# Five-stage transformer kernel on one core: GpSimd forms half of each feed-forward product, head 0 is copied by pairs, TensorE gets filler matmuls

## Chip, cores and metric

The kernel runs as one program on one core of a Trainium2 chip. The metric is the device time of one execution in microseconds (us). All five stages of the computation are in that one program.

## What is computed

The input x has 2 x 1024 tokens of 128 channels, float32: 2048 tokens, 16 tiles of 128. Six residual steps follow, cut here to what matters:

```python
x = x + 0.5 * ffn_fp4(layernorm(x), w_gate, w_up, w_down)      # 128 -> 352 -> 128
x = x + delta_attention(layernorm(x), ...)                     # 16 heads of 8, recurrent state
x = x + 0.5 * ffn_fp4(layernorm(x), w_gate, w_up, w_down)
x = x + 0.5 * mixture(layernorm(x), ...)                       # 8 experts, top 1, and a shared one
x = x + causal_attention(layernorm(x), Wqkv, ...)              # 16 heads of 8, softmax
x = x + 0.5 * mixture(layernorm(x), ...)

def ffn_fp4(x, w_gate, w_up, w_down):
    gate = fp4_linear(x, w_gate)
    y = fp4_linear(x, w_up)
    h = jax.nn.silu(gate) * y
    return fp4_linear(h, w_down)

def fp4_linear(x, w):          # both sides rounded to a grid of 4-bit floats, in blocks of 16
    return jnp.einsum('bsk,nk->bsn', fp4_quant_dequant(x), fp4_quant_dequant(w))
```

The product `silu(gate) * y` of the third group of lines is the one that the change divides between two engines.

## The kernel before

The six steps are stages that run one after another, with a barrier between them; the engines inside a stage run their own programs and wait for each other on semaphores. x stays in SBUF throughout. By the trace the first feed-forward lies at 0 to 88 us, the linear ("delta") attention at 88 to 358, the second feed-forward at 358 to 430, the first mixture at 430 to 521, the causal attention at 522 to 776, the second mixture at 776 to 870.

**Feed-forward (`fp4_ffn`, called twice; names end in `_f` in the trace).** Tokens are treated in 8 pairs of tiles, and x is quantised in groups of four tiles. For a pair, TensorE (`gate_up`, L425) forms gate and up of both tiles, 8 matmul records of 128x352, into the PSUM tile `gu`; ScalarE (`gate`, L511) takes silu of both gates in one instruction into `silu`; VectorE (`quantise_h`, L344) multiplies it by up, straight from PSUM, into `h`, and then quantises h in steps of `Quant.on_vector`: the block maximum (L193), small steps on it, the scaling (L196), two scalar steps on the exponent (L197, L198), and a rounding step with two SBUF inputs (L200; for the last pair it is done in halves, L203 and L204, with the subtraction L205). GpSimd does the rest: a subtraction (`on_gpsimd_round`, L208) and a multiplication by the block's scale (`on_gpsimd_scale`, L211), which gives `hq`. TensorE turns hq into columns (`turn_h`, L434), ScalarE copies them out (`hidden_columns`, L520), TensorE adds the residual and projects down (`residual` L441, `project` L448), ScalarE copies the result back into x. x itself is quantised by the same steps on 512 columns, turned (`turn_x`, L414) and copied (`columns`, L506). `s_h` tells that h of a pair is formed; `gate_up`, `gate` and the rest of `quantise_h` wait for it. There is one buffer of `silu` and one of `h`.

TensorE's order in a feed-forward is turn_x(0), gate_up(0), turn_x(1), turn_x(2), gate_up(1), and then for each pair j: gate_up(j+2), turn_h(j), perhaps one more turn_x, residual(j), project(j).

**`keep_busy` (L106)** puts filler matmuls with the identity into a PSUM place that nobody reads. One call with width 512 shows as two records of 128x512 in the trace. Such fillers stand at several places already, among them 9 calls ahead of the second feed-forward, 5 at the end of the first mixture and 2 at the start of the causal attention.

**Causal attention (`causal_attention`, names end in `_c`).** The projections q and k are split into bf16 parts. VectorE's steps L2250 form the last, low part, and each raises `s_lo`. The parts of head 0 go by `first_head` straight from SBUF (`parts`, the trace says PT) into QA and KA by small DMAs, 12 on SyncE's queue for K and 12 on ScalarE's for Q; those of the other heads go by way of DRAM: eight stores (`qk_parts_dram<-PT`) on SyncE's queue stand behind the first batch of `first_head`, then `all_stored`, then `gather`. TensorE forms V (L2379), waits for head 0's parts, and forms scores (`max_item`, L2402) whose maxima VectorE takes (L2277), nine to a head.

```python
def first_head(eng, m, b):
    eng.wait_ge(s_lo, 4 * b + m + 3)
    o = HALFP * b
    for slot in ORDER[m]:
        eng.dma_start((QA, KA)[m][o:o + DH, 0, :], parts[0:P:HEADS, m, slot, b * SEQ:(b + 1) * SEQ]).then_inc(s_gat[0], 16)
        o += DH
```

**Mixture (`moe_ffn`, names end in `_m`, called twice).** TensorE routes the tokens, forms the shared expert's products (L1618 and others), and counts tokens to slots of 128 rows (`token_numbers`). GpSimd gathers the rows of 46 slots by indirect DMAs (L1578), TensorE runs the experts slot by slot, and GpSimd scatters 46 results (L1583).

## Time and profile before

| | us |
|---|---|
| three runs | 870.09, 871.11, 876.17 |
| their median | 871.11 |
| the profiled execution, whole | 871.86 |
| its span in the trace | 870.1 |

Busy time of the engines in that span: TensorE's matmuls 740.1 us (85%), weight loads 486.1 (56%, beside the matmuls), VectorE 664.9 (76%), ScalarE 387.8 (45%), GpSimd 382.1 (44%). The mean granted TensorE clock is 0.958 of full speed.

The page also cuts the span into 40 slices of 21.75 us. A digit is the busy share in tenths (9 is 90% or more); PEclk is the granted clock in tenths:

```text
PE   0678999899999999758989967599999999798993
DVE  7889889999987889898863348698999999166332
ACT  5224760111215721313453524067888888835351
POOL 3455016787775140254317736233333333302773
PEclk9999999999999999999999989579999999998997
```

The first four slices are the first feed-forward, slices 17 to 20 the second, 21 to 24 the first mixture, 25 to 36 the causal attention, 37 to 40 the second mixture. The clock stands below 9 at slices 24, 26 and 27, around the start of the causal attention, and at 37 and 40 in the last stage.

How to read a group of rows further down: in a timeline, a row is a run of like instructions with its start, its duration from the first start to the last end, and in brackets the idle time of that engine ahead of it and what ended it. DVE is VectorE, ACT ScalarE, POOL GpSimd, SPq SyncE's DMA queue. xN is the number of records.

### The profile page before, as it was taken

The numbers are of one execution on the slowest core, as the hardware profiler recorded it, in microseconds if no ns is written. First come the engines' busy times: TensorE is split into PE (matmuls) and PEld (weight loads), VectorE is DVE, ScalarE is ACT, GpSimd is POOL, SyncE is SP. The second block draws the span as 40 slices with busy tenths as digits, with TensorE's granted clock in tenths as the row PEclk, the third lists the DMA queues.
The fourth block names the chain that finished last, engine by engine and source line by source line (L and its number), as shares of the span: only waits on it lengthen the run. The fifth ranks groups of instructions, "written<-read, shape, count | busy, mean of one in ns | idle before, by whom it ended". The sixth has DMA issues, their size and how long they took to land. (4 is left out here: it accounts for less than half of the span.)

```text
span 870.1 us, 16486 instructions
## 1 busy us (share of the span) xinstructions
PE 740.1 (85%) x6067; PEld 486.1 (56%) x6067; DVE 664.9 (76%) x1167; ACT 387.8 (45%) x701; POOL 382.1 (44%) x551
## 2 busy tenths in 40 slices
PE   0678999899999999758989967599999999798993
PEld 0456457788887988436655634234444444365561
DVE  7889889999987889898863348698999999166332
ACT  5224760111215721313453524067888888835351
POOL 3455016787775140254317736233333333302773
PEclk9999999999999999999999989579999999998997
DMA  3000000000000000410012223584000000002224
GB/s 89 0 1 1 1 1 1 1 2 1 2 1 1 2 1 1 146 35 1 2 55 54 53 76 117 162 145 82 11 8 8 11 9 10 9 5 60 52 56 118
DMA packets 33396, 30.28 MB, mean 35 GB/s; under 512 B 6598, under 2 KB 27654, under 8 KB 33318
## 3 DMA queue, kind: packets, MB, share of 16 engines
q1 hardware_dynamic: 29294, 22.19, 10.3%
q0 software_dynamic: 2944, 6.04, 3.0%
q10 hardware_dynamic: 1080, 1.00, 0.5%
q8 instruction: 50, 0.82, 0.4%
q14 instruction: 28, 0.23, 0.1%
HBM read 16.89 MB, written 10.35 MB: 31 GB/s over the span
## 5 line engine op out<-in xcount | busy, mean ns | idle before, releaser
L2277 DVE TENSOR_REDUCE blockmax<-c_bank 128x8 f32<-128x1024 f32 x144 | 173.2, 1220 | 21.9 <-PE c_bank L2409 17.7
L2338 ACT ACTIVATE PT<-c_bank 128x1024 f32<-128x1024 f32 x144 | 146.9, 1027 | 37.1 <-PE c_bank L2431 34.8
L2445 PE MATMUL c_bank<-PT,V 128*9 128x256 f32 (+1 forms) x1408 | 86.8, 344 | 3.7 <-ACT OT L2330 2.6
L2402 PE MATMUL c_bank<-KA,QA 48*128 48x128 bf16 (+3 forms) x608 | 60.6, 284 | 23.9 <-ACT PT L2338 8.6
L2227 POOL TENSOR_SCALAR_AFFINE_SELECT PT<-PT 128x256 f32<-128x256 f32 x128 | 49.2, 408 | 70.2 <-ACT PT L2338 70.0
L1038 PE MATMUL sums<-prod,ident 128*128 128x128 f32 x512 | 64.9, 281 | 6.0 <-DVE prod L1112 5.0
L1038 PEld LDWEIGHTS sums<-prod,ident 128*128 128x128 f32 x512 | 59.6, 191 | 14.4 <-DVE prod L1112 14.3
L425 PE MATMUL gu_f<-gu_wT,xqT_f 128*128 128x352 f32 x128 | 48.9, 530 | 12.8 <-DVE h_f L344 10.4
L2431 PE MATMUL c_bank<-QA,KA 51*128 51x128 bf16 (+3 forms) x480 | 57.1, 301 | 1.0 <-DVE blockmax L2277 0.7
L1866 DVE TENSOR_TENSOR r_h_m<-r_silu_m,m_bank_m 128x256 f32<-128x256 f32 x46 | 19.4, 421 | 49.9 <-ACT r_silu_m L1764 49.9
L975 POOL TENSOR_TENSOR decayed<-decayed,outer 128x512 f32<-128x512 f32 x32 | 40.7, 1272 | 29.7 <-DVE outer L1131 29.7
L1578 POOL DMA_INDIRECT rows_m<-scaled_rows,source_m x46 | 43.8, 951 | 21.4 <-issue 13.4
L1583 POOL DMA_INDIRECT routed_results<-results_m,target_m x46 | 44.7, 971 | 16.6 <-issue 9.8
L2402 PEld LDWEIGHTS c_bank<-KA,QA 48*128 48x128 bf16 x608 | 21.8, 97 | 48.3 <-issue 21.9
L1652 PE MATMUL m_bank_m<-m_gu,rowsT_m 128*128 x92 | 47.4, 600 | 0.1
L208 POOL TENSOR_TENSOR q_yh_f<-q_yh_f,q_magich_f 128x704 f32<-128x704 f32 (+1 forms) x16 | 25.8, 1612 | 46.4 <-DVE q_yh_f L200 42.3
L1004 ACT COPY s<-sums 128x64 f32<-128x64 f32 x32 | 6.8, 213 | 82.3 <-DVE wt L1128 82.3
L511 ACT ACTIVATE silu_f<-gu_f 128x704 f32<-128x704 f32 x16 | 12.1, 758 | 70.1 <-PE gu_f L425 70.1
L425 PEld LDWEIGHTS gu_f<-gu_wT,xqT_f 128*128 128x128 f32 x128 | 26.4, 218 | 28.9 <-issue 17.6
L2445 PEld LDWEIGHTS c_bank<-PT,V 128*9 128x9 f32 x1408 | 29.0, 89 | 21.5 <-ACT PT L2338 5.5
L1112 DVE TENSOR_TENSOR prod<-hist,keys 128x1024 f32<-128x1024 f32 x30 | 36.6, 1221 | 5.7 <-PE keys L1030 3.0
L2431 PEld LDWEIGHTS c_bank<-QA,KA 51*128 51x128 bf16 x480 | 15.6, 94 | 44.4 <-issue 27.5
(388 smaller groups left out, 1757.2 us busy)
## 6 DMA issues: line engine op xcount, KB each, us to landing
scaled_rows<-xs_m SPq DMA_DIRECT2D x8, 256.0 KB, 2.2
back_m<-routed_results SPq DMA_DIRECT2D x8, 256.0 KB, 3.7
qk_parts_dram<-PT SPq DMA_DIRECT2D x8, 256.0 KB, 2.6
qk_parts_dram<-PT SPq DMA_DIRECT2D x4, 384.0 KB, 3.4
QA<-qk_parts_dram SPq DMA_DIRECT2D x6, 256.0 KB, 4.6
KA<-qk_parts_dram SPq DMA_DIRECT2D x6, 256.0 KB, 6.5
m_gu<-in_rt_gate SPq DMA_DIRECT2D x1, 1024.0 KB, 7.1
m_gu<-in_rt_up SPq DMA_DIRECT2D x1, 1024.0 KB, 9.7
```

The source lines that it names most:

```text
L425: ins = nc.tensor.matmul(gu[:, s, m, 0:FF], xt, k.gu_wT[:, m * FF:(m + 1) * FF], start=True, stop=True)
L975: nc.gpsimd.tensor_tensor(decayed[:, kind], decayed[:, kind], outer1[:, kind], ALU.add).then_inc(s_added[kind], 1)
L1038: ins = nc.tensor.matmul(sums[:, kind, 0], k.ident[:, :], prod[:, kind, e // HALF, :, e % HALF, :], start=(e == 0), stop=(e == DH - 1))
L1578: nc.gpsimd.indirect_dma_start(out=rows[:, j, :], out_offset=None, in_=rows_dram[:, :], in_offset=bass.IndirectOffsetOnAxis(ap=source[:, j ...
L1583: nc.gpsimd.indirect_dma_start(out=result_dram[:, :], out_offset=bass.IndirectOffsetOnAxis(ap=target[:, j:j + 1], axis=0), in_=results[:, ...
L1652: nc.tensor.matmul(gu[:, j % 2, :], rowsT[:, j % 2, :], moe.gu[:, bass.ds(owner[j], 1), :], start=True, stop=True).then_inc(s_gu, 1)
L2227: ins = nc.gpsimd.affine_select(out=diag, in_=diag, compare_op=ALU.is_ge, fill=0.0, base=0, pattern=[[0, BATCH], [1, P]], channel_multipli ...
L2277: nc.vector.tensor_reduce(blockmax[:, h % 2, :, HALFQ * n:HALFQ * (n + 1)], slot_of((1, m)).rearrange("p b (n c) -> p b n c", c=P), AX.X, ...
L2338: nc.scalar.activation(PT[:, u % PRING, :, :], slot_of((0, u)), ACT.Exp, scale=SCALE).then_inc(s_pt, 1)
L2402: ins = nc.tensor.matmul(out[:, b, n * P:end * P], QA[at, h, PLACE[i] * P:(PLACE[i] + 1) * P], KA[at, h, spot * P:(spot + end - n) * P], s ...
L2431: ins = nc.tensor.matmul(out[:, b, o:o + n], KA[at, h, PLACE[j] * P:(PLACE[j] + 1) * P], q, start=True, stop=True)
L2445: ins = nc.tensor.matmul(O[32 * g:32 * g + DH + 1, f * P:f * P + n], V[:, b, j, h, :], PT[:, u % PRING, b, o:o + n], start=(a % len(VALUES ...
```

## The change

1. **Half of the product goes to GpSimd.** `silu` and `h` get two buffers each, and there is a new tile `up`. `gate_up` raises `s_gu` after each of its two tiles. ScalarE takes silu of tile 0, copies its up from PSUM into `up`, and takes silu of tile 1 once the second tile is there. GpSimd forms h of tile 0 from silu and `up` (`form_h`), 352 columns, both inputs in SBUF; VectorE forms h of tile 1 (128x352) and waits for both before it quantises. In GpSimd's program form_h(g-1) stands behind finish_x(g), and form_h(j+2) behind finish_h(j). TensorE's gate_up waits for the copy of up (`s_up`) for its first tile and for `s_silu` and `s_h` for its second.
2. **Order.** gate_up(1) stands ahead of turn_x(2), and so does gate(1) ahead of columns(2) on ScalarE.
3. **Fillers** (`keep_busy`): 5 behind the preparation of the weights in the first feed-forward; 2 ahead of gate_up(1), gate_up(2) and gate_up(3) in both; 1 in the projections of the linear attention and 4 of half width at its end; in the mixtures 1 ahead of the token numbers, 3 of half width among them and 1 behind; 4, 4 and 3 in place of 5 at the end of the first mixture, with waits for the stores and for `s_added` between; in the causal attention 3 in place of 2 at the start, 8 behind the V projections (behind a wait for `s_rest`, RING + 1), and one of half width behind each maximum of the items ahead of the first score.
4. **Head 0 by pairs.** `first_head` moves two slots by one DMA, by the table PAIRED: six DMAs in place of twelve on each queue, each with twice the rows.

The diff, with context cut:

```diff
@@ -301,8 +301,9 @@
         xq = k.sb(f"xq{tag}", [P, 2, XTILES * D], ctx=ctx)
-        silu = k.sb(f"silu{tag}", [P, 2, FF], ctx=ctx)
-        h = k.sb(f"h{tag}", [P, 2, FF], ctx=ctx)
+        silu = k.sb(f"silu{tag}", [P, 2, 2, FF], ctx=ctx)
+        up = k.sb(f"up{tag}", [P, 2, FF], ctx=ctx)
+        h = k.sb(f"h{tag}", [P, 2, 2, FF], ctx=ctx)
         hq = k.sb(f"hq{tag}", [P, 2, FF], ctx=ctx)
...
@@ -340,11 +341,12 @@
                 def quantise_h(j):
-                    dve.wait_ge(s_silu, j + 1)
-                    nc.vector.tensor_tensor(h[:, :, :], silu[:, :, :], gu[:, :, 1, 0:FF], ALU.mult).then_inc(s_h, 1)
+                    dve.wait_ge(s_silu, 2 * j + 2)
+                    nc.vector.tensor_tensor(h[:, j % 2, 1, :], silu[:, j % 2, 1, :], gu[:, 1, 1, 0:FF], ALU.mult).then_inc(s_h, 1)
                     dve.wait_ge(s_h, j + 1)
+                    dve.wait_ge(s_h0, j + 1)
                     wait(dve, s_hq, j - 1)
-                    qh.on_vector(chh, h[:, :, :].rearrange("p s c -> p (s c)"), j % 2, s_hy, j == LAST)
+                    qh.on_vector(chh, h[:, j % 2].rearrange("p s c -> p (s c)"), j % 2, s_hy, j == LAST)
 
@@ -381,6 +383,13 @@
 
+                def form_h(j):
+                    pool.wait_ge(s_silu, 2 * j + 1)
+                    pool.wait_ge(s_up, j + 1)
+                    if j >= 2:
+                        pool.wait_ge(s_hdve, Quant.LINKS * (j - 2) + Quant.SCALED)
+                    nc.gpsimd.tensor_tensor(h[:, j % 2, 0, :], silu[:, j % 2, 0, :], up[:, j % 2, :], ALU.mult).then_inc(s_h0, 1)
+
                 def finish_h(j):
@@ -394,8 +403,12 @@
                     finish_x(g)
+                    if g >= 1:
+                        form_h(g - 1)
                 for j in range(LAST):
                     finish_h(j)
+                    if j + 2 < PAIRS:
+                        form_h(j + 2)
                     if j in XAFTER:
@@ -416,14 +429,17 @@
                     pe.wait_ge(s_xqT, j // 2 + 1)
-                    wait(pe, s_h, j)
+                    wait(pe, s_up, j)
                     for s in range(2):
                         xt = xqT[:, (2 * j + s) * P:(2 * j + s + 1) * P]
+                        if s == 1:
+                            wait(pe, s_silu, 2 * j)
+                            wait(pe, s_h, j)
                         for m in range(2):
...
                             ins = nc.tensor.matmul(gu[:, s, m, 0:FF], xt, k.gu_wT[:, m * FF:(m + 1) * FF], start=True, stop=True)
-                    ins.then_inc(s_gu, 1)
+                        ins.then_inc(s_gu, 1)
 
@@ -470,6 +486,7 @@
                     prepare.on_tensor(pe)
+                    keep_busy(k, y[:, 0, :], 5)
                 else:
@@ -478,9 +495,12 @@
                 turn_x(1, 0)
+                keep_busy(k, y[:, 0, :], 2)
+                gate_up(1)
                 turn_x(2, 0)
-                gate_up(1)
                 for j in range(PAIRS):
+                    if j < 2:
+                        keep_busy(k, (y, tp)[j][:, 0, :], 2)
                     if j + 2 < PAIRS:
@@ -506,9 +526,13 @@
                 def gate(j):
-                    act.wait_ge(s_gu, j + 1)
-                    wait(act, s_h, j)
-                    nc.scalar.activation(silu[:, :, :], gu[:, :, 0, 0:FF], ACT.Silu).then_inc(s_silu, 1)
+                    act.wait_ge(s_gu, 2 * j + 1)
+                    wait(act, s_h0, j - 1)
+                    nc.scalar.activation(silu[:, j % 2, 0, :], gu[:, 0, 0, 0:FF], ACT.Silu).then_inc(s_silu, 1)
+                    nc.scalar.copy(up[:, j % 2, :], gu[:, 0, 1, 0:FF]).then_inc(s_up, 1)
+                    act.wait_ge(s_gu, 2 * j + 2)
+                    wait(act, s_h, j - 1)
+                    nc.scalar.activation(silu[:, j % 2, 1, :], gu[:, 1, 0, 0:FF], ACT.Silu).then_inc(s_silu, 1)
 
@@ -532,8 +556,8 @@
                 columns(1)
+                gate(1)
                 columns(2)
-                gate(1)
                 for j in range(LAST):
@@ -762,6 +786,7 @@
                 turn(1)
+                keep_busy(k, ps[:, 3, :], 1)
                 project(0)
@@ -1399,6 +1424,7 @@
                 project(NB - 1)
+                keep_busy(k, ps[:, ORDER[0], 0].rearrange("p q n -> p (q n)"), 4, BANK // 2)
 
@@ -1607,12 +1633,16 @@
                 def token_numbers():
+                    keep_busy(k, shared_y[:, 1, :], 1)
                     pe.wait_ge(s_number, 2)
                     for t in range(TILES):
+                        if t % GROUP == 0 and t > 0:
+                            keep_busy(k, shared_y[:, 1, :], 1, BANK // 2)
                         pe.wait_ge(s_lane, t // GROUP + 1)
...
                     ins.then_inc(s_found, 1)
+                    keep_busy(k, shared_y[:, 1, :], 1)
 
@@ -1713,8 +1743,11 @@
                 if out is None:
+                    keep_busy(k, gu[:, 0, :], 4)
                     pe.wait_ge(s_stored, 16 * SLOTS)
-                    keep_busy(k, gu[:, 0, :], 5)
+                    keep_busy(k, gu[:, 0, :], 4)
+                    pe.wait_ge(s_added, 1)
+                    keep_busy(k, gu[:, 0, :], 3)
 
@@ -1883,8 +1916,7 @@
 GATHERED = (((0, 2), (0, 4)), ((2, 4), (0, 4)))
-ROWS = [[slot for first, end in ranges for slot in range(first, end)] for ranges in STORED]
-ORDER = [[rows[n] for first, end in ranges for n in range(first, end)] for rows, ranges in zip(ROWS, GATHERED)]
+PAIRED = ((slice(1, 3), slice(0, 1), slice(1, 2)), (slice(0, 1), slice(0, 3, 2), slice(1, 3)))
 PRODUCTS = 6
@@ -2089,10 +2121,10 @@
             eng.wait_ge(s_lo, 4 * b + m + 3)
-            o = HALFP * b
-            for slot in ORDER[m]:
-                eng.dma_start((QA, KA)[m][o:o + DH, 0, :], parts[0:P:HEADS, m, slot, b * SEQ:(b + 1) * SEQ]).then_inc(s_gat[0], 16)
-                o += DH
+            for n, slots in enumerate(PAIRED[m]):
+                o = HALFP * b + 2 * DH * n
+                eng.dma_start((QA, KA)[m][o:o + 2 * DH, 0, :], parts[0:P:HEADS, m, slots, b * SEQ:(b + 1) * SEQ].to_broadcast(
+                    [DH, 2, SEQ])).then_inc(s_gat[0], 16)
 
@@ -2367,7 +2399,7 @@
 
-                keep_busy(k, bank[:, 7, :], 2)
+                keep_busy(k, bank[:, 7, :], 3)
                 pe.wait_ge(s_w, 6 * 16)
@@ -2380,6 +2412,8 @@
                         ins.then_inc(s_v, 1)
+                pe.wait_ge(s_rest, RING + 1)
+                keep_busy(k, bank[:, 4, :], 8)
                 pe.wait_ge(s_vcopy, 4)
@@ -2391,7 +2425,7 @@
                     if m % NMX == 0:
-                        pe.wait_ge(s_gat[group_of(h)], 16 * 2 * BATCH * (PRODUCTS if h == 0 else 2))
+                        pe.wait_ge(s_gat[group_of(h)], 16 * 2 * BATCH * (len(PAIRED[0]) if h == 0 else 2))
                     free_slot(pe, (1, m))
@@ -2452,6 +2486,8 @@
                         max_item(maxima)
+                        if u < 0:
+                            keep_busy(k, bank[:, 6, :], 1, BANK // 2)
                         maxima += 1
```

On TensorE, at the start of the first feed-forward, the program before has these rows (engine lines of before; `htp_f<-ident,xq_f` is turn_x, `gu_f` the gate and up products, `hq_f` turn_h):

```order
L277 MATMUL gu_f<-ident,w_quantised 96x128
L414 MATMUL htp_f<-ident,xq_f 128x128 x4
L425 MATMUL gu_f<-gu_wT,xqT_f 128x352 x4
L414 MATMUL htp_f<-ident,xq_f 128x128 x8
L425 MATMUL gu_f<-gu_wT,xqT_f 128x352 x8
L434 MATMUL htp_f<-ident,hq_f 128x128 x2
L434 MATMUL htp_f<-ident,hq_f 96x128
L434 MATMUL htp_f<-ident,hq_f 128x128 x2
L434 MATMUL htp_f<-ident,hq_f 96x128
L441 MATMUL y_f<-residual,ident 128x256
```

In the changed kernel the same place reads:

```order
L277 MATMUL gu_f<-ident,w_quantised 96x128
L106 MATMUL y_f<-ident 128x512 x5
L427 MATMUL htp_f<-ident,xq_f 128x128 x4
L441 MATMUL gu_f<-gu_wT,xqT_f 128x352 x4
L427 MATMUL htp_f<-ident,xq_f 128x128 x4
L106 MATMUL y_f<-ident 128x512 x2
L441 MATMUL gu_f<-gu_wT,xqT_f 128x352 x4
L427 MATMUL htp_f<-ident,xq_f 128x128 x4
L106 MATMUL y_f<-ident 128x512 x2
L441 MATMUL gu_f<-gu_wT,xqT_f 128x352 x4
L450 MATMUL htp_f<-ident,hq_f 128x128 x2
L450 MATMUL htp_f<-ident,hq_f 96x128
```

Fillers (`y_f<-ident`, 128x512) now stand ahead of turn_x(0), gate_up(1) and gate_up(2), and the gate and up products of pair 1 have moved ahead of the third turn_x.

On GpSimd, in the first feed-forward, from the scale step of the first group of x on, the rows before are (`q_yx` is x, `q_yh` is h):

```order
L208 TENSOR_TENSOR q_yx_f<-q_yx_f,q_magicx_f 128x512
L211 TENSOR_TENSOR xq_f<-q_yx_f,q_scalex_f 128x512
L208 TENSOR_TENSOR q_yx_f<-q_yx_f,q_magicx_f 128x512
L211 TENSOR_TENSOR xq_f<-q_yx_f,q_scalex_f 128x512
L208 TENSOR_TENSOR q_yx_f<-q_yx_f,q_magicx_f 128x512
L211 TENSOR_TENSOR xq_f<-q_yx_f,q_scalex_f 128x512
L208 TENSOR_TENSOR q_yh_f<-q_yh_f,q_magich_f 128x704
L211 TENSOR_TENSOR hq_f<-q_yh_f,q_scaleh_f 128x704
L208 TENSOR_TENSOR q_yh_f<-q_yh_f,q_magich_f 128x704
```

And in the changed kernel:

```order
L208 TENSOR_TENSOR q_yx_f<-q_yx_f,q_magicx_f 128x512
L211 TENSOR_TENSOR xq_f<-q_yx_f,q_scalex_f 128x512
L208 TENSOR_TENSOR q_yx_f<-q_yx_f,q_magicx_f 128x512
L211 TENSOR_TENSOR xq_f<-q_yx_f,q_scalex_f 128x512
L391 TENSOR_TENSOR h_f<-silu_f,up_f 128x352
L208 TENSOR_TENSOR q_yx_f<-q_yx_f,q_magicx_f 128x512
L211 TENSOR_TENSOR xq_f<-q_yx_f,q_scalex_f 128x512
L391 TENSOR_TENSOR h_f<-silu_f,up_f 128x352
L208 TENSOR_TENSOR q_yh_f<-q_yh_f,q_magich_f 128x704
L211 TENSOR_TENSOR hq_f<-q_yh_f,q_scaleh_f 128x704
L391 TENSOR_TENSOR h_f<-silu_f,up_f 128x352
L208 TENSOR_TENSOR q_yh_f<-q_yh_f,q_magich_f 128x704
```

A product of 128x352 (`h_f<-silu_f,up_f`) has come in behind the second and the third group of x, and further on behind the scale step of each of the first six pairs.

On SyncE's queue, at the middle of the causal attention's projections, before:

```order
L2130 DMA qk_parts_dram<-PT 128x3x512
L2130 DMA qk_parts_dram<-PT 128x512
L2094 DMA KA<-PT 8x1024 x12
L2130 DMA qk_parts_dram<-PT 128x2x512 x2
L2130 DMA qk_parts_dram<-PT 128x3x512
L2130 DMA qk_parts_dram<-PT 128x512
```

After the change:

```order
L2162 DMA qk_parts_dram<-PT 128x3x512
L2162 DMA qk_parts_dram<-PT 128x512
L2126 DMA KA<-PT 16x1x1024 x6
L2162 DMA qk_parts_dram<-PT 128x2x512 x2
L2162 DMA qk_parts_dram<-PT 128x3x512
L2162 DMA qk_parts_dram<-PT 128x512
```

The twelve transfers of head 0 have become six of 16 rows (the "1x" is a broadcast axis of length one), at the same place between the stores.

## Rows read from the trace of the kernel before

**Rows 1.** Timeline of one pair, first feed-forward: start us, us, engine, line, out<-in

```profile
65.14 0.82 PE L434 MATMUL htp_f<-ident,hq_f 128*128 128x128 f32 x6
...
65.99 0.59 ACT L520 COPY hqT_f<-htp_f 128x512 f32<-128x512 f32 x1
...
66.13 0.89 DVE L344 TENSOR_TENSOR h_f<-silu_f,gu_f 128x704 f32<-128x704 f32 x1
...
66.13 1.68 POOL L208 TENSOR_TENSOR q_yh_f<-q_yh_f,q_magich_f 128x704 f32<-128x704 f32 x1 [3.26 <-DVE q_yh_f L200]
...
67.05 0.90 DVE L193 TENSOR_REDUCE gu_f<-h_f 128x44 f32<-128x704 f32 x1
...
67.89 1.39 POOL L211 TENSOR_TENSOR hq_f<-q_yh_f,q_scaleh_f 128x704 f32<-128x704 f32 x1
...
68.34 2.53 PE L425 MATMUL gu_f<-gu_wT,xqT_f 128*128 128x352 f32 x8
...
70.73 0.89 DVE L200 SCALAR_TENSOR_TENSOR q_yh_f<-q_xsh_f,q_magich_f 128x704 f32<-128x704 f32 x1
...
71.70 0.89 DVE L344 TENSOR_TENSOR h_f<-silu_f,gu_f 128x704 f32<-128x704 f32 x1
```

**Rows 2.** Timeline at the first feed-forward's start, idle time before in brackets

```profile
24.81 1.11 PE L414 MATMUL htp_f<-ident,xq_f 128*128 128x128 f32 x4 [6.66 <-POOL xq_f L211]
...
26.69 5.03 PE L425 MATMUL gu_f<-gu_wT,xqT_f 128*128 128x352 f32 x8 [0.77 <-ACT xqT_f L506]
...
32.55 0.89 DVE L344 TENSOR_TENSOR h_f<-silu_f,gu_f 128x704 f32<-128x704 f32 x1 [2.37 <-ACT silu_f L511]
```

**Rows 3.** Groups by line: busy us, mean ns | idle before and its releaser

```profile
L344 DVE TENSOR_TENSOR h_f<-silu_f,gu_f 128x704 f32<-128x704 f32 x16 | 14.2, 886 | 6.9 <-ACT silu_f L511 6.5
```

**Rows 4.** Durations by line, ns min/median/max; first to last start

```profile
L197 DVE TENSOR_SCALAR q_magicx_f<-q_xsx_f x8: 427/785/1523, 20.7 to 386.1; 128x512 int32<-128x512 int32 x8
...
L203 DVE SCALAR_TENSOR_TENSOR q_yh_f<-q_xsh_f,q_magich_f x2: 526/526/526, 81.9 to 422.6; 128x352 f32<-128x352 f32 x2
...
L208 POOL TENSOR_TENSOR q_yx_f<-q_yx_f,q_magicx_f x8: 1264/1268/1269, 22.4 to 388.9; 128x512 f32<-128x512 f32 x8
```

**Rows 5.** Timeline, last pair of the first feed-forward

```profile
82.48 1.14 POOL L208 TENSOR_TENSOR q_yh_f<-q_yh_f,q_magich_f 128x352 f32<-128x352 f32 x1 [2.07 <-DVE q_yh_f L203]
...
82.87 1.14 DVE L205 TENSOR_TENSOR q_yh_f<-q_yh_f,q_magich_f 128x352 f32<-128x352 f32 x1
```

**Rows 6.** Timeline of the causal attention's start, with SyncE's queue

```profile
536.14 3.73 PE L2379 MATMUL c_bank<-c_wqkv,xnT_c 128*128 128x128 f32 x32
...
537.41 9.37 SPq L2094 DMA_DIRECT2D KA<-PT  x12
...
540.49 0.69 DVE L2250 TENSOR_TENSOR PT<-qk_rest,PT 128x512 bf16<-128x512 f32 x1 [0.51 <-POOL PT L2195]
...
548.43 0.61 PE L2402 MATMUL c_bank<-KA,QA 48*128 48x128 bf16 x4 [8.55 <-DMA KA<-PT]
...
560.52 0.61 PE L2402 MATMUL c_bank<-KA,QA 48*128 48x128 bf16 x4 [3.40 <-DMA QA<-qk_parts_dram]
...
561.38 8.01 DVE L2277 TENSOR_REDUCE blockmax<-c_bank 128x8 f32<-128x1024 f32 x7 [1.41 <-PE c_bank L2409]
```

**Rows 7.** Windows: busy PE, PEld, DVE, ACT, POOL; clock; DMA share; GB/s

```profile
40.00:42.00 2.00, 2.00 (x4) 1.06 (x4) 1.86 (x5) 0.00 (x0) 1.26 (x1) 0.50 0.00 0
...
548.00:560.00 12.00, 6.82 (x70) 3.61 (x70) 10.58 (x10) 0.00 (x0) 0.00 (x0) 0.50 0.73 226
```

**Rows 8.** Costliest groups of the page: GpSimd's indirect DMAs

```profile
L1578 POOL DMA_INDIRECT rows_m<-scaled_rows,source_m x46 | 43.8, 951 | 21.4 <-issue 13.4
L1583 POOL DMA_INDIRECT routed_results<-results_m,target_m x46 | 44.7, 971 | 16.6 <-issue 9.8
```

**Rows 9.** Durations of the fillers ahead of the second feed-forward

```profile
L106 PE MATMUL y_f<-ident x18: 592/592/667, 357.8 to 365.2; 128*128 128x512 f32 x18
```

**Rows 10.** Timeline of the last stage, the four shared products

```profile
798.50 3.78 PE L1618 MATMUL m_bank_m<-xnT_m,m_shared_gu 128*128 128x512 f32 x4 [1.10 <-DVE sh_hT_m L1779]
```

4 lines of the change are left out of this document (2 added, 2 removed).

## The prediction

> **What bounds the kernel now.** I read the busy time by slices first (the table above), then the timeline of one pair of token tiles in a feed-forward, then the timeline around the places where the diff adds or moves work.
>
> In the steady part of a feed-forward one pair takes 5.57 us: VectorE's product starts at 66.13 and the next at 71.70. [rows 1] shows two loops that are nearly equal. The first is TensorE with ScalarE: transposes of h from 65.14 to 65.96, ScalarE's copies of them from 65.99, then the down-projection, and with no idle time behind it (68.34) the next gate and up products. Nothing in that loop waits for VectorE, so it makes 5.57 by itself. The second is VectorE's own: product 66.13 to the maximum at 67.05 (0.92), from there 3.68 to the start of the last step at 70.73, and a next product can follow 0.81 later (the last 0.08 overlap): 5.41. Taking work off VectorE therefore gives nothing in the steady pairs; TensorE's loop stands 0.16 above it. What there is to gain lies where VectorE waits for a product's silu: 6.9 us over both feed-forwards, 2.4 of them ahead of the very first one [rows 2, 3].
>
> The other thing to see is a resource that VectorE and GpSimd share. A scalar step of VectorE over 128x512 takes 427 ns at best and 1523 at worst [rows 4]. At 82.87 a subtraction of 352 columns lasts 1.14 us on VectorE and ends 0.39 behind GpSimd's (83.62), though 352 columns with two SBUF inputs take 0.526 alone [rows 4, 5]. So VectorE's last three steps of a pair (two scalar steps and one with two SBUF inputs) and every GpSimd step exclude each other, less an overlap of 0.14 at a hand-over (0.53 - 0.39).
>
> In the causal attention the chain runs through a DMA queue: SyncE issues twelve small transfers for head 0 in 9.37 us, TensorE waits 8.55 for them, and 3.40 again for the gather of head 1, whose stores stand behind the twelve [rows 6]. Meanwhile the granted clock is 0.50, the lower level of 1.2 GHz [rows 7]. In the mixture stages GpSimd's indirect DMAs (46 a stage) go nearly back to back [rows 8].
>
> **GpSimd's half of the product.** Each of 16 pairs loses a 128x704 product on VectorE (0.887) and gets one of 128x352. Half would be 0.44, the nearest row of that width is 0.526; I take 0.52, so VectorE's own loop falls by 0.37 to 5.04. ScalarE gets one copy and one more start per pair, but its first silu and the copy lie beside the second tile's products (1.2 of the 2.5 us of gate and up), and its copy at 65.99 waits for the transposes, not for silu: free; without that cover about 0.5 a pair.
>
> GpSimd adds one product of 352 columns with two full inputs. 512 columns take 1.268 and 704 take 1.68 [rows 1, 4], 2.1 ns a column: 0.94. Its day per pair was 3.15 (66.13 to 69.28), so GpSimd has room; the port has not. Counted from the end of VectorE's last step: round and scale hold the port until 3.07, VectorE's first scalar step, due at 3.03, takes it to 3.60, GpSimd's waiting product slips in and ends at 4.39, the second scalar step ends at 4.77, the last step at 5.69. The pair takes 5.7 where VectorE alone would take 5.04. If ScalarE's copy comes later, the product falls behind the last step, pushes round and scale back by 0.79, and the sum is the same. Against 5.04 that is a toll of 0.66; in early pairs, where GpSimd's product finds the port free, 0 to 0.5. I take 0.55 for all 14 intervals between first and last product: 7.7. Lower bound: 8 steady intervals still meet TensorE's 5.57 (8 x 0.53 = 4.2), the others pay nothing. Upper bound: all port work adds up in full, 1.68 + 1.39 + 0.94 + 0.53 + 0.53 + 0.89 and 0.25 of semaphores, 6.2, a toll of 1.17, 16.4 in all. The intervals: 14 x 0.37 = 5.2 off, the 4.5 of waits off too (6.9 - 2.4; gate_up(1) no longer stands behind turn_x(2), and the clock is held), 7.7 on: -2.0, between -5.5 and +6.7.
>
> The Trainium skill, SBUF — State Buffer, section "Who interferes with whom", says that the port pair is an exclusive lock for the whole instruction, and that a VectorE instruction with two SBUF inputs contends with a GpSimd instruction that reads SBUF. The trace agrees on who excludes whom, but shows an overlap at a hand-over. By the rule without that overlap a pair would take 6.2 and the feed-forwards would gain nothing.
>
> **Fillers in the feed-forwards.** A filler is two records of 0.43 us at full clock ([rows 9]: 18 started from 357.8 to 365.2), so 0.86; at half clock 1.7. The eight products of the first pair take 5.03, twice the 2.5 of later ones, and gate_up(2) runs at a granted 0.50 [rows 1, 2, 7]. The five fillers ahead of turn_x(0) lie in an idle stretch of 6.66 [rows 2]: 4.3 at full clock, 6.4 at half of each, hidden either way, 8.5 at half clock, 1.9 too much. VectorE was free at 30.18 and waited 2.37; now GpSimd's product cuts once into the third quantise of x (0.6), so the first product starts at 30.8: -1.8. In the second feed-forward nothing was waited for there, and the same 0.6 is a loss. The pairs of fillers ahead of gate_up(1) to (3) stand where TensorE waits for VectorE. Behind the last product 0.37 each is saved: -0.7. Both feed-forwards: -2.0 - 1.8 + 0.6 - 0.7 = **-3.9** (-7.4 to +4.8).
>
> **Head 0 by pairs.** Twelve transfers become six on each queue, 0.78 each by SyncE's row. Batch 1 needs the last low part, VectorE's at 540.49 + 0.69 = 541.2, so SyncE's last three end at 541.2 + 3 x 0.78 = 543.5 instead of 546.8: -3.3 for what follows on that queue, the eight stores and the gather of head 1. No row shows a transfer of the new shape; at twice the cost the gain is 1.0. I take the row's cost and keep the double for the range. Data lands 1.6 behind the last issue, at 545.1. But eight fillers now stand ahead of head 0: from 539.87, 16 x 0.43, to 546.7 at full clock. So head 0 starts 1.7 earlier, not 3.3; its nine maxima end near 558, head 1's gather lands at 557.2 and head 1 no longer waits for it (1.41): VectorE starts it at 558.0, not 561.38, -3.4. With the clock held, the next maxima and the projections at the stage's start should gain too, no row prices it: 0 to 2, I take 1.1. **-4.5**, between -1.0 and -6.
>
> **Fillers in the mixture stages.** The four shared products behind token_numbers take 3.78 in the last stage, where four records at 0.43 are 1.7 [rows 9, 10]. The added 0.86 + 3 x 0.43 + 0.86 fit into the gaps between VectorE's lanes. That brings the expert loop some 2 us forward, but GpSimd's scatters can only close the waits that they have: 16.6 of idle time over 46, of which 0.29 each is issue (13.4 over 46 gathers), leaves 3.2 in both stages [rows 8]. I take **-2.2**; lower bound 0. The fillers at the end of the first mixture stage and of the linear attention, and the one in its projections, lie ahead of a barrier or of VectorE: nothing.
>
> **Sum.** -3.9 - 4.5 - 2.2 = -10.6 on an execution of 871.9 (span 870.1), which stands 0.75 above the median of the three runs, 871.1: 860.5 against the median. I say 860.7.
>
> **Rivals.**
> - The port eats it. For it, the two steps of [rows 5] that last over twice their time; against it, the overlap at each hand-over. At 6.2 a pair the feed-forwards cost 4.8 and the total is 869; at a toll of 0.85 they give nothing and it is 865. Chance 0.18.
> - The pairs cost double to issue: attention gives 1.0 to 2, total about 864. For it, twice the rows in each transfer; against it, nothing moves but 32 KB in each. 0.14.
> - More than forecast: toll near the lower bound, projections at full clock too: 856. 0.10.
> - Slower than before: the fillers run at half clock where they stand ahead of real work. The place is the causal attention: three ahead of turn_tiles(0) would end 3.0 late and eight take 13.7, 5.2 beyond the 8.5 that TensorE waited; with what head 1 still saves, +6.8. It decides as soon as a record takes over 0.53 us. With the feed-forwards at -1.5 and nothing from the mixtures: 876.4. Against it, the 32 records of 128 columns right ahead of the eight go at 0.12 each [rows 6]. 0.05.
> - Forecast: 0.53.
>
> **Numbers.** A measurement of this kernel tells about 1% (8.7 us) from no change. The forecast's own range is 857 to 864; faster by over 1% is under 862.4, which takes three quarters of it, the larger gain and little of the first two rivals: 0.59. Slower by over 1% needs 879.8, beyond the last rival: 0.03. The range reaches into both partial rivals: 855.5 to 868.
>
> **What would show it.** Right: steady pairs of 5.6 to 6.0 us, VectorE's scalar steps of 704 columns at 0.8 to 1.4 us in many pairs (526 ns now), first product near 30.8, maxima of head 0 from 547.5 less what the feed-forwards gave, six transfers on each queue at about 0.78, a granted clock near 1.0 through head 0 and around token_numbers. Wrong: pairs of 5.2 (then TensorE's loop was no loop), pairs above 6.2, transfers of over 1.2 us, or head 0 not earlier.

## The result and the profile after

| | before | changed | ratio (95% interval) |
|---|---|---|---|
| median, 8 runs each | 871.74 us | 866.12 us | 0.9921 (0.9892 to 0.9951) |
| lowest and highest run | 870.09, 876.17 | 861.60, 868.72 | |
| profiled execution, whole and span | 871.86, 870.1 | 867.65, 865.8 | |

The kernel is 0.8% faster. The forecast was 860.7 in 855.5 to 868.0, so the time is in the range and 5.4 us above the forecast, and the gain is under the 1% for which I had given 0.59. To see where the time went, read the start of VectorE's first layer-norm step (L129) of each stage; from one to the next is a stage's duration in us (the first stage counts from the span's start, the last to its end):

| kernel | ratio to before | ffn 1 | linear | ffn 2 | mixture 1 | causal | mixture 2 |
|---|---|---|---|---|---|---|---|
| before | | 89.25 | 268.60 | 72.39 | 91.46 | 254.75 | 93.65 |
| changed | 0.9921 (0.9892 to 0.9951) | 90.16 | 268.84 | 74.91 | 90.71 | 249.63 | 91.55 |
| 1 all but the feed-forward part | 0.9913 (0.9890 to 0.9935) | 89.9 | 268.6 | 73.9 | 90.8 | 254.5 | 91.7 |
| 2 the feed-forward part alone | 0.9990 (0.9966 to 1.0014) | 88.2 | 269.0 | 72.4 | 91.5 | 256.3 | 92.6 |
| 3 GpSimd's half alone | 1.0091 (1.0059 to 1.0123) | 92.5 | 273.1 | 75.6 | 91.4 | 254.8 | 93.9 |
| 4 fillers and order in the feed-forwards alone | 0.9909 (0.9881 to 0.9938) | 85.9 | 270.1 | 70.4 | 92.8 | 253.1 | 91.4 |
| 5 changed, product whole on VectorE | 0.9855 (0.9838 to 0.9872) | 86.9 | 268.7 | 70.4 | 90.8 | 249.2 | 91.8 |
| 6 changed, last pair whole on VectorE | 0.9905 (0.9879 to 0.9931) | 89.0 | 269.3 | 71.9 | 90.8 | 250.1 | 91.4 |
| 7 changed, both halves on VectorE | 0.9842 (0.9825 to 0.9858) | 86.5 | 269.0 | 70.3 | 90.8 | 250.1 | 91.7 |
| 8 pairs of head 0 alone | 0.9957 (0.9938 to 0.9976) | 89.2 | 273.0 | 72.4 | 92.8 | 249.9 | 91.6 |
| 9 changed, three more fillers in gate_up(3) | 0.9902 (0.9873 to 0.9932) | 87.8 | 270.3 | 71.5 | 90.7 | 252.5 | 91.9 |
| 10 causal attention's fillers alone | 1.0020 (0.9991 to 1.0049) | 90.7 | 270.3 | 72.4 | 93.0 | 256.4 | 93.6 |
| 11 mixtures' fillers alone | 0.9958 (0.9938 to 0.9979) | 89.6 | 270.1 | 72.4 | 90.9 | 254.9 | 91.4 |
| 12 changed, with 6 and 9 | 0.9897 (0.9863 to 0.9931) | 86.8 | 269.3 | 70.9 | 91.0 | 252.4 | 91.8 |

The stage columns come from one profiled execution each, the ratios from 4 to 10 runs each against before on the same chip. Of run 10's ten executions the slowest (884.73 us) was in a slower state of the chip and is left out of its ratio. A stage whose code is as in before still moves by 1 to 4 us between executions (linear attention: 268.6 in before, 273.0 in run 8); so a stage's figure is used below only where rows say what moved, or where several runs agree.

In the profiled execution the changed kernel gained 5.12 in the causal attention and 2.85 in the mixtures, and lost 3.43 in the feed-forwards (161.64 became 165.07). The forecast had -4.5, -2.2 and -3.9. The feed-forwards' 3.43 is a figure of this one execution: run 2 has the same feed-forward code and took 160.58. The groups of the listing by line that answer to [rows 3, 8]:

```profile
L1609 POOL DMA_INDIRECT routed_results<-results_m,target_m x46 | 44.6, 970 | 14.0 <-issue 10.7 <-DVE results_m L1876 3.4
...
L391 POOL TENSOR_TENSOR h_f<-silu_f,up_f 128x352 f32<-128x352 f32 x16 | 18.3, 1141 | 23.7 <-ACT silu_f L531 21.5 <-ACT up_f L532 2.2
...
L345 DVE TENSOR_TENSOR h_f<-silu_f,gu_f 128x352 f32<-128x352 f32 x16 | 8.3, 517 | 8.2 <-ACT silu_f L535 8.0
```

VectorE waits longer for silu than before: 8.2 instead of 6.9, although its product has become half as long (517 ns). GpSimd's product takes 1141 ns in the mean; alone it takes 0.93. The scatters' idle time fell from 16.6 to 14.0.

One pair of the first feed-forward, then the fifth product of each feed-forward, and the end of the first, from the timeline (it answers to [rows 1]):

```profile
60.80 0.52 DVE L345 TENSOR_TENSOR h_f<-silu_f,gu_f 128x352 f32<-128x352 f32 x1 [2.77 <-ACT silu_f L535]
...
65.63 1.13 POOL L391 TENSOR_TENSOR h_f<-silu_f,up_f 128x352 f32<-128x352 f32 x1 [1.54 <-ACT silu_f L531]
...
66.37 0.52 DVE L345 TENSOR_TENSOR h_f<-silu_f,gu_f 128x352 f32<-128x352 f32 x1 [0.41 <-ACT silu_f L535]
...
71.20 1.33 POOL L391 TENSOR_TENSOR h_f<-silu_f,up_f 128x352 f32<-128x352 f32 x1 [1.34 <-ACT silu_f L531]
...
71.94 0.52 DVE L345 TENSOR_TENSOR h_f<-silu_f,gu_f 128x352 f32<-128x352 f32 x1 [0.21 <-ACT silu_f L535]
...
76.77 1.51 POOL L391 TENSOR_TENSOR h_f<-silu_f,up_f 128x352 f32<-128x352 f32 x1 [1.15 <-ACT silu_f L531]
...
77.51 0.52 DVE L345 TENSOR_TENSOR h_f<-silu_f,gu_f 128x352 f32<-128x352 f32 x1
...
78.25 1.67 POOL L208 TENSOR_TENSOR q_yh_f<-q_yh_f,q_magich_f 128x704 f32<-128x704 f32 x1
...
81.44 0.88 PE L450 MATMUL htp_f<-ident,hq_f 128*128 128x128 f32 x6 [0.40 <-POOL hq_f L211]
...
85.29 1.28 ACT L570 ACT_TABLE_LOAD   x1
...
86.58 0.37 ACT L573 COPY hqT_f<-htp_f 128x256 f32<-128x256 f32 x1
...
404.56 0.52 DVE L345 TENSOR_TENSOR h_f<-silu_f,gu_f 128x352 f32<-128x352 f32 x1 [4.01 <-ACT silu_f L535]
```

The steady pair is 71.94 - 66.37 = 5.57, as before: VectorE waits for silu at 66.37 (0.41) and 71.94 (0.21), so TensorE's loop still makes the pair. VectorE's own time, 5.57 less that wait, grows from pair to pair (5.16, 5.36, 5.57), as GpSimd's product slips along beside it (1.13, 1.33, 1.51 us). At 60.80 and 404.56 VectorE stood idle for 2.77 and 4.01. And at the end GpSimd's last product (76.77, 1.51) holds back its own round for the pair before (78.25, where [rows 1] show it beginning with VectorE's product), and TensorE then waits for hq at 81.44. What that delays is on ScalarE: its table load (85.29, 1.28) stands behind the copy of that pair's result, and the last pair's columns are copied only when it ends (86.58).

The waits of 2.77 and 4.01 come with a fallen clock. Windows of the changed kernel (the columns of [rows 7]: the third number from the end is the granted clock):

```profile
50.00:56.00 6.00, 4.79 (x17) 3.71 (x18) 5.72 (x10) 2.18 (x5) 3.96 (x3) 0.55 0.02 4
392.00:402.00 10.00, 8.28 (x28) 6.60 (x29) 8.20 (x12) 2.17 (x5) 5.13 (x4) 0.50 0.00 0
```

The clock is at 0.55 of full in the first and at 0.50, the level of 1.2 GHz, in the second, while the turn of x, the down-projection and gate_up(4) run. Ahead of it, TensorE had waited 0.96 and 1.64 in gate_up(3), between its tiles and ahead of its last product:

```profile
45.45 1.35 PE L441 MATMUL gu_f<-gu_wT,xqT_f 128*128 128x352 f32 x4
...
47.76 0.83 PE L441 MATMUL gu_f<-gu_wT,xqT_f 128*128 128x352 f32 x2 [0.96 <-DVE h_f L345]
...
50.23 1.23 PE L441 MATMUL gu_f<-gu_wT,xqT_f 128*128 128x352 f32 x2 [1.64 <-DVE q_xsh_f L196]
```

The causal attention's start, with SyncE's queue (answers to [rows 6]; the stage starts at 524.62 in the changed kernel, at 521.70 before). First head 0's maxima in the kernel before:

```profile
549.36 10.27 DVE L2277 TENSOR_REDUCE blockmax<-c_bank 128x8 f32<-128x1024 f32 x9 [5.79 <-PE c_bank L2409]
```

Then the changed kernel:

```profile
540.19 4.88 SPq L2126 DMA_DIRECT2D KA<-PT  x6
...
541.71 7.03 PE L106 MATMUL c_bank<-ident 128*128 128x512 f32 x16
...
549.30 10.27 DVE L2309 TENSOR_REDUCE blockmax<-c_bank 128x8 f32<-128x1024 f32 x9 [3.73 <-PE c_bank L2443]
...
559.83 5.93 DVE L2309 TENSOR_REDUCE blockmax<-c_bank 128x8 f32<-128x1024 f32 x5
```

Six transfers take 4.88 us, 0.81 each. VectorE's first maximum is 24.7 behind the stage's start, and head 1's 35.2; before they were at 549.36 and 561.38, 27.7 and 39.7.

### The profile page after: what moved, and what is told of

The parts are those of the page before. It is cut to its first block and busy times, and to the rows that moved or that the text cites. A ratio compares the mean times of both kernels' runs of the same rounds, so it can differ in the third digit from the quotient of the medians.

```text
span 865.8 us, 16814 instructions
## 1 busy us (share of the span) xinstructions
PE 771.9 (89%) x6191; PEld 502.7 (58%) x6191; DVE 665.4 (77%) x1167; ACT 397.1 (46%) x733; POOL 399.9 (46%) x567
## 5 line engine op out<-in xcount | busy, mean ns | idle before, releaser
L2436 PE MATMUL c_bank<-KA,QA 48*128 48x128 bf16 (+3 forms) x608 | 56.1, 266 | 9.0 <-ACT PT L2370 8.6
L441 PE MATMUL gu_f<-gu_wT,xqT_f 128*128 128x352 f32 x128 | 45.9, 496 | 8.9 <-DVE q_xsh_f L196 5.6
L2436 PEld LDWEIGHTS c_bank<-KA,QA 48*128 48x128 bf16 x608 | 20.7, 94 | 34.8 <-issue 16.6
L441 PEld LDWEIGHTS gu_f<-gu_wT,xqT_f 128*128 128x128 f32 x128 | 24.3, 202 | 25.9 <-DVE q_xsh_f L196 8.7
L995 POOL TENSOR_TENSOR decayed<-hist,aa 128x512 f32<-128x512 f32 x30 | 37.6, 1274 | 0.0
L1055 PE MATMUL keys<-kT,pick 128*128 128x128 f32 x256 | 32.3, 279 | 3.8 <-DVE outer_own L1161 1.4
```

The costliest lines, as they stand in the source:

```text
L441: ins = nc.tensor.matmul(gu[:, s, m, 0:FF], xt, k.gu_wT[:, m * FF:(m + 1) * FF], start=True, stop=True)
L2436: ins = nc.tensor.matmul(out[:, b, n * P:end * P], QA[at, h, PLACE[i] * P:(PLACE[i] + 1) * P], KA[at, h, spot * P:(spot + end - n) * P], s ...
```

## Experiments

**Runs 1 to 4: the change taken apart.** Run 1 is the kernel before with the diff's hunks outside `fp4_ffn`, run 2 that with the hunks in it. Run 3 has of these only GpSimd's half, run 4 only this:

```diff
+                    keep_busy(k, y[:, 0, :], 5)
...
+                keep_busy(k, y[:, 0, :], 2)
+                gate_up(1)
                 turn_x(2, 0)
-                gate_up(1)
                 for j in range(PAIRS):
+                    if j < 2:
+                        keep_busy(k, (y, tp)[j][:, 0, :], 2)
...
+                gate(1)
                 columns(2)
-                gate(1)
```

> The kernel before with all of the change but its feed-forward part: the pairs of head 0 and the fillers outside the feed-forwards; both feed-forwards as before. Theory A (the stages add up, and the feed-forward part costs): stages read against the profile before give causal attention -5.1, mixtures -2.8 together, linear attention +0.2, feed-forwards 0, so about -7.7 us, 863 to 865. Theory B (the gain elsewhere exists only because the feed-forward part shifts the clock's phase): causal attention and mixtures fall by less than half of that, 867 or more.

Measured 0.9913, some 7.6 us. Theory A in the total, but not in the stages: the profiled execution, the slowest of its eight (871.21), had its causal attention at 254.5, with the clock at 0.50 from 560 to 576.

> The kernel before with the feed-forward part alone (GpSimd's half of the product, the order of gate_up(1) and turn_x(2), the fillers in both). Theory A: first feed-forward +0.9, second +0.9 with the clock held and +2.5 where it falls to 0.50 behind the fourth product; in all +1 to +4, 872 to 875. Rival, my forecast: -3.9, 867.

Measured 0.9990: nothing gained, and nothing lost that the runs can tell. My forecast of -3.9 for this part was wrong: 0.9955 lies outside the interval (0.9966 to 1.0014).

> The kernel before with GpSimd's half of the product alone, without the new order and without fillers in the feed-forwards. If the loss is the clock at the fourth pair, it stays here: an interval of 7 us or more once per feed-forward, and more half clock than in the run with fillers; total 873 to 877. If the loss comes from the fillers themselves, this is faster than the run with all of the feed-forward part, 870 or below. In both cases the last pair's product on GpSimd puts the stage's end back by 0.9 each.

Measured 1.0091, 8 us slower (882 us, above my 873 to 877). GpSimd's half alone is a loss, and the fillers are not its cause.

> The kernel before with the new order and the fillers in the feed-forwards alone, the product whole on VectorE. If the fillers are worth something by themselves: first product 1.8 earlier in the first feed-forward, a granted clock near 1.0 at 38 to 44, waits for silu (6.9 in all) down to 4 or less, total -2 to -4, 867 to 869. If they only stand in idle time: within 1 of the kernel before.

Measured 0.9909: the fillers and the order in the feed-forwards alone bring as much as the whole change. The first product starts at 30.11 (32.55 before), and the waits for silu fall to 1.9:

```profile
L344 DVE TENSOR_TENSOR h_f<-silu_f,gu_f 128x704 f32<-128x704 f32 x16 | 14.1, 884 | 1.9 <-ACT silu_f L515 1.4
```

What the division costs on top of them is run 2 against run 4, 0.9990 / 0.9909 = 1.0082, some 7 us. The two feed-forwards took 156.3 in run 4 and 160.6 in run 2; the other 2.7 us are not traced to a row.

**Run 5: the changed kernel with the product whole on VectorE** (run 1 and run 4 together).

> The changed kernel with the product whole on VectorE again: all fillers, the new order and the pairs of head 0 stay. Theory A (parts add up; GpSimd's half costs 2 us in each feed-forward and the rest gains): ratio to the kernel before 0.991 x 0.991 = 0.982, 13 to 15 us faster than before and 6 to 9 faster than the changed kernel, 857 to 860; feed-forwards 86 and 70.4. Rival (the rest gains only once, since both sets of fillers buy the same thing, a clock that stays up): 863 to 866, no better than the changed kernel.

Measured 0.9855, below the changed kernel's interval. The parts nearly add up: 0.9913 x 0.9909 would be 0.9823, 3 us less, about what the intervals leave open.

**Run 7: port or structure.** Everything stays but the engine of tile 0's product, which now reads up straight from PSUM, so that gate_up waits for it too:

```diff
                 def quantise_h(j):
                     dve.wait_ge(s_silu, 2 * j + 2)
+                    nc.vector.tensor_tensor(h[:, j % 2, 0, :], silu[:, j % 2, 0, :], gu[:, 0, 1, 0:FF], ALU.mult).then_inc(s_h0, 1)
                     nc.vector.tensor_tensor(h[:, j % 2, 1, :], silu[:, j % 2, 1, :], gu[:, 1, 1, 0:FF], ALU.mult).then_inc(s_h, 1)
...
-                    if j + 2 < PAIRS:
-                        form_h(j + 2)
...
                     wait(pe, s_up, j)
+                    wait(pe, s_h0, j)
```

> The changed kernel with both half products on VectorE (tile 0 straight from PSUM as two instructions of 352 columns), silu divided, up still copied, all buffers and fillers as in the change: only the engine of tile 0's product differs. Port theory (GpSimd's instruction blocks VectorE's steps): feed-forwards fall to 86 to 87 and 70 to 71, total 858 to 861. Rival (the divided silu and gate_up with its two waits cost the time, whoever multiplies): feed-forwards stay at 88 to 90 and 72 to 75, total 865 or more.

Measured 0.9842, the lowest ratio of all though not told apart from run 5's 0.9855, and 0.9842 / 0.9921 = 0.992 of the changed one. The divided silu and its copies cost nothing that the runs can tell; having GpSimd form the half does. This run does not say yet by which way: the port, GpSimd's own queue or the moment at which h is ready. The fifth product's wait is 0.34 here, and the pairs stay at 5.57:

```profile
57.73 0.52 DVE L345 TENSOR_TENSOR h_f<-silu_f,gu_f 128x352 f32<-128x352 f32 x1 [0.34 <-ACT silu_f L526]
...
63.30 0.52 DVE L345 TENSOR_TENSOR h_f<-silu_f,gu_f 128x352 f32<-128x352 f32 x1
...
68.87 0.52 DVE L345 TENSOR_TENSOR h_f<-silu_f,gu_f 128x352 f32<-128x352 f32 x1
```

**Run 6: the last pair whole on VectorE.**

```diff
+                    if j == LAST:
+                        nc.vector.tensor_tensor(h[:, j % 2], silu[:, j % 2], gu[:, :, 1, 0:FF], ALU.mult).then_inc(s_h, 1)
...
-                    if j + 2 < PAIRS:
+                    if j + 2 < LAST:
                         form_h(j + 2)
```

> The changed kernel with the last pair's product whole on VectorE, the other seven divided as in the change. If GpSimd's product ahead of the last pair's quantising puts finish_h(6) and with it the stage's end back, each feed-forward ends 0.6 to 1.0 earlier behind the same last product, 1.2 to 2 in all. If the loss at the end comes from ScalarE (its table load standing behind the residual), nothing changes.

```profile
76.94 0.89 DVE L346 TENSOR_TENSOR h_f<-silu_f,gu_f 128x704 f32<-128x704 f32 x1
77.01 1.67 POOL L208 TENSOR_TENSOR q_yh_f<-q_yh_f,q_magich_f 128x704 f32<-128x704 f32 x1 [1.95 <-DVE q_yh_f L200]
...
80.20 0.67 PEld L453 LDWEIGHTS htp_f<-ident,hq_f 128*128 128x128 f32 x6 [0.56 <-POOL hq_f L211]
...
84.10 1.28 ACT L573 ACT_TABLE_LOAD   x1
...
88.97 0.19 DVE L129 TENSOR_TENSOR ln_tmp_d<-ln_stats 128x16 f32<-128x16 f32 x1 [0.53 <-PEq L319]
```

GpSimd's round starts with the last product again (77.01 behind 76.94) and hq is ready for TensorE at 80.20 instead of 81.44. ScalarE's table load starts 84.10 - 76.94 = 7.16 behind the last product instead of 85.29 - 77.51 = 7.78. From the last product to the next stage's first step it is 88.97 - 76.94 = 12.03, against 90.16 - 77.51 = 12.65 in the changed kernel: 0.6 in each feed-forward. That is what the table load moved by. In the total, 0.9905 against 0.9921 cannot be told apart.

**Run 9: the clock.** Three more fillers in gate_up(3):

```diff
                         if s == 1:
+                            if j == 3:
+                                keep_busy(k, tp[:, 0, :], 1)
                             wait(pe, s_silu, 2 * j)
...
                             if j >= 1 and s == m == 1:
+                                if j == 3:
+                                    keep_busy(k, tp[:, 0, :], 2)
                                 pe.wait_ge(s_hdve, Quant.LINKS * (j - 1) + Quant.SCALED)
```

> The changed kernel with three more fillers inside gate_up(3): one (0.86) ahead of its second tile, two (1.7) ahead of its last product, where TensorE stood idle 0.96 and 1.64. If the half clock behind the fourth product is what makes VectorE wait 2.8 and 4.0 for the fifth pair's silu, the clock stays at 1.00 through 50 to 57 and 390 to 403, the interval between the fourth and the fifth product falls from 7.9 and 9.2 to 6.2 to 6.7, and the total to 861 to 864. Rival (the wait comes from the order of work, not from the clock): intervals stay above 7.5, total 866.

```profile
50.00:56.00 6.00, 5.01 (x31) 3.98 (x31) 5.72 (x10) 2.18 (x5) 3.97 (x3) 1.00 0.02 4
392.00:402.00 10.00, 8.50 (x53) 6.67 (x54) 9.24 (x15) 4.58 (x11) 7.43 (x5) 1.00 0.00 0
```

```profile
52.74 0.51 DVE L345 TENSOR_TENSOR h_f<-silu_f,gu_f 128x352 f32<-128x352 f32 x1
...
57.91 0.52 DVE L345 TENSOR_TENSOR h_f<-silu_f,gu_f 128x352 f32<-128x352 f32 x1
...
58.79 0.89 DVE L193 TENSOR_REDUCE gu_f<-h_f 128x44 f32<-128x704 f32 x1 [0.36 <-POOL h_f L391]
...
62.74 0.93 POOL L391 TENSOR_TENSOR h_f<-silu_f,up_f 128x352 f32<-128x352 f32 x1 [0.94 <-ACT silu_f L535]
62.78 1.64 DVE L200 SCALAR_TENSOR_TENSOR q_yh_f<-q_xsh_f,q_magich_f 128x704 f32<-128x704 f32 x1
...
64.35 0.51 DVE L345 TENSOR_TENSOR h_f<-silu_f,gu_f 128x352 f32<-128x352 f32 x1
...
70.05 0.51 DVE L345 TENSOR_TENSOR h_f<-silu_f,gu_f 128x352 f32<-128x352 f32 x1
```

The clock is 1.00 in both windows, and VectorE no longer waits: the fifth product follows the fourth after 57.91 - 52.74 = 5.17 instead of 7.95. Without that wait VectorE is what makes the pair, and the port shows by itself. The next intervals are 6.44, 5.70 and 5.70, where run 4 has 5.57 each: at 62.78 VectorE's last step takes 1.64 instead of 0.89, behind GpSimd's product of 62.74, and at 58.79 it waits 0.36 for GpSimd's half. The feed-forwards took 159.3 instead of 165.1, but the total is 0.9902 (866.08, not my 861 to 864), which is not told apart from 0.9921: in this execution the clock fell at 258 to 262, 564 to 570 and 750 to 754 instead. Run 12 adds run 6's edit to it.

> The changed kernel with both mends: the fillers inside gate_up(3) and the last pair's product whole on VectorE. What is left of GpSimd's half is then its port time alone. Theory: the two mends add up, 2 to 3 for the clock and 1.3 for the end, 860 to 862, still not below the kernel with the product on VectorE (859.6 to 860.4), since the first product stays 0.6 late and two early intervals 0.3 each. Rival: GpSimd's half then wins 1 to 2 over it, 858.

Measured 0.9897. By the profiled executions the feed-forwards took 157.7 with both mends, 165.1 without and 156.8 in run 7: clock and last pair are 7.4 of the 8.3, and 0.9 is left, 0.6 of it in the second feed-forward, where the clock held in both. The total stays 4 us above run 7's (863.97 against 859.61 in the medians), above my 860 to 862; that it stays above run 7 is as I had it. Most of the rest is the causal attention, 252.4 against 250.1, with a granted clock of 0.72 from 562 to 568 where run 7 kept 1.00. Whether the divided feed-forward makes such falls further on more likely is open.

**Runs 8 and 10: the causal attention's two parts, each alone on before.**

> The kernel before with head 0's parts copied by pairs alone, no fillers. Six transfers take 4.9 instead of 9.4 on each queue. Theory of the queue: head 0's maxima start 3 earlier, the stage takes 2 to 4 less, 868 to 870. Theory of the clock: the maxima and the scores go on at a granted 0.50 up to about 574 and give most of it back: within 1 of before. As forecast, the pairs bring 3.3 on the queue.

> The kernel before with the causal attention's fillers alone (3 at the start, 8 behind V, one of half width behind each early maximum), twelve transfers for head 0 as before. Theory (the queue is most of it): head 0's maxima start as late as before (26.7 behind the stage's start), the clock is near 1.0 through them, the stage takes 1 to 2 less, 870 to 872. Rival (the clock is most of it): the stage takes 4 to 5 less, as in the changed kernel, 867 to 869.

Pairs alone: stage 249.9, -4.8, at a granted 0.50 from 548 to 574.

```profile
543.10 4.77 SPq L2093 DMA_DIRECT2D KA<-PT  x6
...
550.34 10.28 DVE L2276 TENSOR_REDUCE blockmax<-c_bank 128x8 f32<-128x1024 f32 x9 [1.97 <-PE c_bank L2408]
...
562.21 8.01 DVE L2276 TENSOR_REDUCE blockmax<-c_bank 128x8 f32<-128x1024 f32 x7 [1.26 <-PE c_bank L2408]
```

Head 0's first maximum stands 550.34 - 527.39 = 23.0 behind the stage's start, 1.7 earlier than with the fillers, head 1's 34.8, 0.4 earlier. The nine maxima take 10.28 at half clock, as at full (10.27 in the changed kernel): VectorE bounds them. Fillers alone: the stage took 256.4 in the profiled execution and the total is 1.0020. Its timeline and a window:

```profile
541.97 9.04 SPq L2094 DMA_DIRECT2D KA<-PT  x12
...
554.16 1.22 PE L106 MATMUL c_bank<-ident 128*128 128x256 f32 x2
...
556.17 1.22 DVE L2277 TENSOR_REDUCE blockmax<-c_bank 128x8 f32<-128x1024 f32 x1 [0.68 <-PE c_bank L2411]
...
558.08 1.23 DVE L2277 TENSOR_REDUCE blockmax<-c_bank 128x8 f32<-128x1024 f32 x1 [0.68 <-PE c_bank L2411]
```

```profile
552.00:568.00 16.00, 15.55 (x92) 7.47 (x94) 10.37 (x9) 0.00 (x0) 0.00 (x0) 0.57 0.73 205
```

Twelve transfers still take 9.04. The eight fillers ended 2.64 us before head 0's parts landed, TensorE stood idle for that time, and behind it the clock fell:

```profile
552.45 0.40 PE L2404 MATMUL c_bank<-KA,QA 48*128 48x128 bf16 x4 [2.64 <-DMA KA<-PT]
```

From 552 to 568 the granted clock is 0.57; the two records of a half-width filler, 0.70 at full clock, then take 1.22, and the maxima come every 1.91 (556.17, 558.08) instead of every 1.14. A filler in that loop is a cost as soon as the clock is down. Across all runs the pairs' gain is steadier than one profile: the stage took 253.1 to 256.4 in the six kernels with twelve transfers, and 249.2 to 252.5, once 254.5, in the eight with six.

**Run 11: the mixtures' fillers alone.**

> The kernel before with the mixtures' fillers alone. As forecast: the four shared products take 1.7 instead of 3.8, 2.2 to 2.9 off both stages together, 869 to 871. Rival (GpSimd's gathers and scatters bound the stage whatever the clock): within 0.5 of before.

Measured 0.9958, stages 90.9 and 91.4, together -2.8; the four shared products take 1.98:

```profile
799.90 1.98 PE L1622 MATMUL m_bank_m<-xnT_m,m_shared_gu 128*128 128x512 f32 x4 [0.15 <-DVE sh_hT_m L1786]
```

The last stage took 91.6 and 91.4 in runs 8 and 4 too, which have no fillers there, and whose clock did not fall at 798 to 804: the fillers hold what some executions keep without them. Over all kernels, both mixtures together took 182.3 to 182.8 in the eight with fillers and 184.1 to 186.6 in the six without.

## Why the prediction was right and wrong

**TensorE's loop makes the steady pair: right.** 5.57 before, and in runs 4 and 7. For the changed kernel I had named 5.6 to 6.0, and it shows 5.57 too, but only because VectorE comes out of its wait of 2.77 with time in hand (waits of 0.41, 0.21, none); in run 9, without that wait, VectorE makes the pair, 5.70.

**"GpSimd's half: -2.0, between -5.5 and +6.7": the step that failed.** It took "the 4.5 of waits" off and had "the clock is held" as its reason. In the changed kernel VectorE's waits for silu came to 8.0 instead (2.77, 4.01 and four small ones). By the starts of the products, the error of 7.3 in the feed-forwards splits so:

| both feed-forwards | forecast | changed kernel |
|---|---|---|
| up to the first product | -1.2 | -0.9 |
| first to last product | -2.0 | +3.3 |
| behind the last product | -0.7 | +1.05 |

Two things make it up. (1) The clock. gate_up(3) now begins with its first tile early and then waits twice, the clock fell behind that, and VectorE waited for the fifth pair's silu: 2.77 and 4.01 here, 1.51 and 1.45 in run 2 (same feed-forward code), 3.76 and 3.35 in run 3, against 0.70 in run 4 and 0.34 in run 7 (twice each), where VectorE forms all of h. Runs 9 and 12, which fill the two gaps, have no such wait. (2) The end. GpSimd's product for the last pair stands ahead of its round for the pair before, and ScalarE's table load comes later with it: 0.6 in each stage by run 6, where I had counted "0.37 each is saved" as if VectorE bounded the end. The fillers and the order, by themselves in run 4, took 5.4 off the feed-forwards; of my sum -1.8 and the 4.5 belong to them, 6.3. GpSimd's half is then what I had at +2.4 (7.7 - 5.2 + 0.6 - 0.7), and runs 2 against 4 and the changed kernel against run 5 put it at +6 to +7 in the total. The toll of the port was sized well: I had 5.7 for a pair, and run 9 shows 5.70 where nothing else bounds, after one interval of 6.44. The sign that I had named, scalar steps of 0.8 to 1.4 us "in many pairs", came in 9 of the 32 steps.

The Trainium skill, SBUF — State Buffer, section "Who interferes with whom", calls the port pair an exclusive lock, held for the whole instruction. Run 9's rows agree: a step of 0.89 took 1.64 beside a GpSimd product of 0.93. The overlap at a hand-over stays too: the product ended at 62.74 + 0.93 = 63.67, and the step at 62.78 + 1.64 = 64.42, so it ran from 64.42 - 0.89 = 63.53. A steady pair of 6.2, by the rule without the overlap, did not come.

**"First product at 30.8, -1.8; +0.6 in the second": right within 0.3.** 31.05 in the changed kernel, 30.71 in run 2 against 30.11 in run 4, without GpSimd's product. Run 5, also without it, had 31.09, but there VectorE was free 0.95 earlier and waited for silu.

**Head 0 by pairs, -4.5: right in size (-5.12), wrong in its parts.** I had given the clock through the maxima and the projections 1.1 of it. Run 8 has 4.8 off the stage at half clock, from the queue: 4.77 for six transfers instead of 9.37. The fillers put head 0's start back by 1.7, as I had it, and brought nothing that run 8 lacks.

**Fillers in the mixtures, -2.2: right in place and sign, 0.7 too small** (-2.9, and -2.8 in run 11). The scatters' idle time fell by 2.6.

The sum: forecast -3.9 - 4.5 - 2.2 = -10.6, in the profiled execution +3.43 - 5.12 - 2.85 and +0.24 in the linear attention = -4.30. The feed-forwards' 7.3 is the whole error of this execution and more. The time is in the range partly by luck: my own range was 857 to 864, which 866.12 misses, and what takes it in is the width added for the rivals. None of them had the clock fall inside a feed-forward. The nearest in number, the port that eats the gain (865), is not what happened: the toll was near the forecast's.

The rival that ends slower, fillers at half clock ahead of real work, did not come in the changed kernel, whose clock was at 1.00 from 548 to 578; run 10 shows that it exists. The rival of transfers at double cost did not come either: 0.81 each.
